# Other order of units, an expert's products moved forward, and a divided last addition in a soft mixture of experts

### Which function is being tuned?

```python
x = layernorm(x)                                        # [b, n, d], b = 4 on a core
se = layernorm(slot_embeds) * scale                     # [16 experts, 64 slots, 128]
logits = einsum('bnd,esd->bnes', x, se)
dispatch = softmax(logits, axis=1)                      # over tokens
combine = softmax(logits.reshape(B, N, 16 * 64), -1)    # over all slots
slots = einsum('bnd,bnes->besd', x, dispatch)
gate = gelu(einsum('besd,edf->besf', slots, Wg) + bg)   # f = 256
up = einsum('besd,edf->besf', slots, Wu) + bu
eout = einsum('besf,efo->beso', gate * up, Wd) + bd
y = einsum('bns,bso->bno', combine, eout)               # out = x_in + y
```

### Which lines change?

The units run in another order, so that the second half of sequences 2 and 3 come last: the first half of the slots is then complete two units before the end. In the last unit the gate products of expert 0 are put between `shift_tokens` and `turn_parts`, and its up products between `turn_parts` and `spread_sums`. The down products of the last expert go to a PSUM bank that a gate product used before, and don't wait for the bias addition of expert 14. At the end VectorE adds the halves of all sequences first and inverts the sums; for sequences 0 and 1 ScalarE then multiplies by the inverse and GpSimd adds the residual, and VectorE does both for sequences 2 and 3.

```diff
-        UNITS = 2 * NSEQ
+        ORDER = ((0, 0), (0, 1), (1, 0), (1, 1), (2, 0), (3, 0), (2, 1), (3, 1))
+        UNITS = len(ORDER)
...
-            b, h = divmod(u, 2)
+            b, h = ORDER[u]
...
+        def down_at(e):
+
+            return down_bank[e % 2] if e < E1 - 1 else gate_bank[(e - 1) % 2][:, 0:EC]
...
+                    if b < NSEQ // 2:
+                        sync.wait_ge(s["yadd_first"], 2 * b + 2)
+                    else:
+                        sync.wait_ge(s["yadd"], 2 * b + 2 - NSEQ)
...
+                for i in range(NSEQ):
+                    pool.wait_ge(s["divided"], i + 1)
+                    p.tensor_tensor(part(X, i), part(X, i), weighted[:, i * EW:i * EW + P], ALU.add).then_inc(s["yadd_first"], 1)
...
+                def hidden_half(e, n):
+                    bank, done = ((gate_bank[e % 2], "gate_ps"), (up_bank[e % 2], "up_ps"))[n]
+                    pe.wait_ge(s["slT"], UNITS - 2 if e < E1 // 2 else UNITS)
+                    pe.wait_ge(s["w_low"], 2 * e + n + 1)
+                    weights = high_at(e, n), of_expert(w_low[n], e)
+                    for f in range(FC1):
+                        last = product(nc, bank[:, f * EC:(f + 1) * EC], cut(weights, f * P, P), cut(slT, e * EC, EC))
+                    last.then_inc(s[done], 1)
...
+                shift_tokens(UNITS - 1)
+                pe.wait_ge(wloaded, 48)
+                pe.wait_ge(s["CT"], 2 * (UNITS - 1))
+                hidden_half(0, 0)
+                turn_parts(UNITS - 1)
+                hidden_half(0, 1)
+                spread_sums(UNITS - 1)
+                shift_slots(UNITS - 1)
+                slots(UNITS - 1)
...
-                    if e:
+                    if 0 < e < E1 - 1:
                         pe.wait_ge(s["eo"], 2 * e)
...
-                pe.wait_ge(wloaded, 48)
-
-                gate_up(0)
                 pe.wait_ge(s["D"], UNITS)
                 gate_up(1)
...
+                for i in range(NSEQ):
+                    act.wait_ge(s["rt"], i // 2 + 1)
+                    values = weighted[:, i * EW:i * EW + P]
+                    a.activation(values, values, ACT.Identity, scale=rt[:, i:i + 1]).then_inc(s["divided"], 1)
...
-                    if b:
-                        add_sequence(b - 1)
-                add_sequence(NSEQ - 1)
+                    invert_sums(b)
+                for b in range(NSEQ // 2, NSEQ):
+                    add_sequence(b)
```

More of the change, by code:

```diff
@@ L1586, in slots_of @@
         def slots_of(part, u):
-            b, h = divmod(u, 2)
+            b, h = ORDER[u]
             return part[:, :].rearrange("p (e b s) -> p b e s", e=E1, b=NSEQ)[:, b, h * E1 // 2:(h + 1) * E1 // 2]
         names = ("padz xng xn1 xn xT_ps xTh xTr xT lT_ps nmn mt lS_ps nmx zs shift rz_ps rz part rows_ps rows "
-                 "max_split max_part max_rows_ps max_rows D_ps CT_ps D CT sl_ps slots slots_high slT early_high w_high w_low gate_ps up_ps gelu h dn_ps bias sums eo y_ps en0 en half_added both rt yadd")
+                 "max_split max_part max_rows_ps max_rows D_ps CT_ps D CT sl_ps slots slots_high slT early_high w_high w_low gate_ps up_ps gelu h dn_ps bias sums eo y_ps en0 en half_added both rt divided yadd yadd_first")
         s = {n: sem(n) for n in names.split()}
@@ L1623, in _ @@
                 for b in range(NSEQ):
-                    sync.wait_ge(s["yadd"], 2 * b + 2)
+                    if b < NSEQ // 2:
+                        sync.wait_ge(s["yadd_first"], 2 * b + 2)
+                    else:
+                        sync.wait_ge(s["yadd"], 2 * b + 2 - NSEQ)
                     sync.dma_start(out[b * SEQ:(b + 1) * SEQ, :].rearrange("(t p) d -> p t d", p=P),
@@ L1923, in slots @@
                             turn_maxima(u + 1)
-                        last = mm(slots_bank[:, :], part(xn, 2 * b + t), DD[:, t * SLOTS + h * 512:t * SLOTS + (h + 1) * 512], start=t == 0, stop=t == 1)
+                        last = mm(slots_bank[:, :], part(xn, 2 * b + t), DD[:, t * SLOTS + u % 2 * 512:t * SLOTS + (u % 2 + 1) * 512], start=t == 0, stop=t == 1)
                     last.then_inc(s["sl_ps"], 1)
@@ L1993, in _, with gate_up @@
                 slots(0)
-                for u in range(1, UNITS):
+                def hidden_half(e, n):
[6 more added lines that the diff above has]
+                    last.then_inc(s[done], 1)
+                def gate_up(e):
+                    if e >= 2:
+                        pe.wait_ge(s["h"], e - 1)
+                    for n in range(2):
+                        hidden_half(e, n)
+                for u in range(1, UNITS - 1):
                     shift_tokens(u)
-                    if u + 1 < UNITS:
-                        slot_logits(u + 1, 0)
+                    slot_logits(u + 1, 0)
                     if u == TURN:
@@ L2000, in _ @@
                     turn_parts(u)
-                    if u + 1 < UNITS:
-                        slot_logits(u + 1, 1)
+                    slot_logits(u + 1, 1)
                     spread_sums(u)
                     shift_slots(u)
-                    if u + 1 < UNITS:
-                        token_logits(u + 1)
+                    token_logits(u + 1)
                     slots(u)
[L2009 to L2019, removed]
+                shift_tokens(UNITS - 1)
[7 more added lines that the diff above has]
+                slots(UNITS - 1)
                 def down(e):
                     pe.wait_ge(s["h"], e + 1)
-                    if e:
+                    if 0 < e < E1 - 1:
                         pe.wait_ge(s["eo"], 2 * e)
@@ L2027, in down @@
                         for f in range(FC1):
-                            last = mm(down_bank[e % 2][:, c * P:(c + 1) * P], part(hh[e % 2], f * NSEQ // 2 + c), part(W[2], e * FC1 + f), start=f == 0, stop=f == FC1 - 1)
+                            last = mm(down_at(e)[:, c * P:(c + 1) * P], part(hh[e % 2], f * NSEQ // 2 + c), part(W[2], e * FC1 + f), start=f == 0, stop=f == FC1 - 1)
                     last.then_inc(s["dn_ps"], 1)
@@ L2446, in add_tokens, with invert_sums @@
                     v.scalar_tensor_tensor(both, y_tile(i, EW), by_half(en)[:, i, 1:2], both, ALU.mult, ALU.add).then_inc(s["both"], 1)
-                def add_sequence(b):
+                def invert_sums(b):
                     sums = weighted[:, :].rearrange("p (t w) -> p t w", w=EW)[:, 2 * b:2 * b + 2, P]
@@ L2451, in add_sequence @@
                     v.reciprocal(rt[:, 2 * b:2 * b + 2], sums).then_inc(s["rt"], 1)
+                def add_sequence(b):
                     dve.wait_ge(s["rt"], b + 1)
@@ L2476, in expert_out @@
                         to = eo[k % 2][e % 2 * S1:(e % 2 + 1) * S1].rearrange("p (c o d) -> p o c d", c=NSEQ // 2, o=2)[:, odd, :, 0:P]
-                        v.tensor_tensor(to, tile3(down_bank[e % 2][at], NSEQ // 2), over(bd[:, e * D:(e + 1) * D], NSEQ // 2)[at], ALU.add).then_inc(s["eo"], 1)
+                        v.tensor_tensor(to, tile3(down_at(e)[at], NSEQ // 2), over(bd[:, e * D:(e + 1) * D], NSEQ // 2)[at], ALU.add).then_inc(s["eo"], 1)
                 hidden(0)
```

### What does the profiler show before the change?

How to read it: one execution, slowest core, us unless ns; L and a number is a source line. 1 busy time by engine, 2 the same in 40 slices (tenths; PEclk the granted TensorE clock), 3 DMA queues, 4 the chain that set the end, 5 groups by cost and what they waited for, 6 DMA issues and landing times.

```text
span 375.3 us, 6088 instructions; the slowest of 8 cores (372.6 to 375.3 us)
## 1 busy us (share of the span) xinstructions
PE 350.3 (93%) x2067; PEld 275.5 (73%) x2067; DVE 259.9 (69%) x621; ACT 224.9 (60%) x462; POOL 183.5 (49%) x219
## 2 busy tenths in 40 slices
PE   6899899999999999999999889988999998999983
PEld 2535376777777777878788769877677776999982
DVE  5675789999968736556777776555877874745555
ACT  3888978677879666697643550215488675444310
POOL 2003455668768677767782323412347574635300
PEclk9999999999999999999999999999999998999997
DMA  6792283000000000000000598000300000000001
GB/s 157 175 256 60 57 249 98 0 0 3 1 1 2 0 0 2 1 1 2 0 0 2 126 301 243 4 2 1 113 2 3 0 2 0 3 2 0 2 2 56
DMA packets 18942, 18.07 MB, mean 48 GB/s; under 512 B 2720, under 2 KB 15360, under 8 KB 18784
## 3 DMA queue, kind: packets, MB, share of 16 engines
q1 hardware_dynamic: 18768, 17.62, 17.2%
q10 hardware_dynamic: 144, 0.07, 0.1%
HBM read 17.15 MB, written 0.52 MB: 47 GB/s over the span
## 4 chain that ended last, share of the span: by engine, by line
PE 61%; DVE 16%; ACT 4%; issue 4%; POOL 2%; POOLq 0%; DVEq 0%; ACTq 0%
PE bank L132 7%; PE bank L134 7%; PE bank L133 7%; PE bank L1924 4%; PE bank L2028 4%; PE bank L2044 4%; PE bank L1737 3%; PE bank L1044 2%; PE bank L1046 2%; PE bank L1045 2%; DVE m_hs L1356 2%; PE bank L1845 2%; PE bank L1748 2%; PE bank L1847 1%; PE bank L1846 1%
## 5 line engine op out<-in xcount | busy, mean ns | idle before, releaser
L1221 POOL TENSOR_TENSOR m_hT_low<-m_hs,m_hT_high 128x512 fp32r<-128x512 f32 x63 | 85.4, 1360 | 42.0 <-ACT m_hT_high L1148 41.9
L1356 DVE TENSOR_TENSOR m_hs<-m_hs,bank 128x512 f32<-128x512 f32 x64 | 43.5, 682 | 34.9 <-ACT m_hs L1142 23.2
L1148 ACT CAST m_hT_high<-m_hs 128x512 fp32r<-128x512 f32 x64 | 39.6, 618 | 16.1 <-DVE m_hs L1356 16.1
L1142 ACT ACTIVATE m_hs<-bank 128x512 f32<-128x512 f32 x64 | 38.3, 599 | 11.0 <-PE bank L134 10.8
L2193 ACT ACTIVATE second_work<-bank,kept_bg 128x256 f32<-128x256 f32 x32 | 13.4, 471 | 27.3 <-PE bank L134 27.3
L2463 DVE SCALAR_TENSOR_TENSOR second_work<-bank,kept_bu,second_work 128x256 f32<-128x256 f32 x32 | 14.0, 479 | 18.7 <-ACT second_work L2193 18.5
L1044 PE MATMUL bank<-m_hT_high,down_high 128*128 128x512 f32 x60 | 23.9, 399 | 0.2 <-DVE stage L1364 0.2
L1045 PE MATMUL bank<-m_hT_low,down_high 128*128 128x512 f32 x60 | 23.6, 393 | 0.0
L1046 PE MATMUL bank<-m_hT_high,down_low 128*128 128x512 f32 x60 | 23.5, 392 | 0.0
L2028 PE MATMUL bank<-wd,second_work 128*128 128x128 f32 x128 | 17.0, 276 | 1.1 <-DVE second_work L2477 1.1
L1924 PE MATMUL bank<-first_work,XN 128*128 128x512 f32 x32 | 17.4, 654 | 0.4 <-DVE l_rz L2297 0.4
(11 more groups left out here) (560 smaller groups left out, 1091.9 us busy)
## 6 DMA issues: line engine op xcount, KB each, us to landing
stage<-in_w_gate_dram SPq DMA_DIRECT2D x8, 256.0 KB, 5.2
stage<-in_w_up_dram SPq DMA_DIRECT2D x8, 256.0 KB, 5.6
stage<-in_w_down_dram SPq DMA_DIRECT2D x8, 256.0 KB, 7.4
wg<-in_Wg_dram SPq DMA_DIRECT2D x1, 2048.0 KB, 13.0
wu<-in_Wu_dram SPq DMA_DIRECT2D x1, 2048.0 KB, 18.7
second_work<-in_bd_dram SPq DMA_DIRECT2D x1, 1024.0 KB, 5.5
const<-in_const_dram SPq DMA_DIRECT2D x1, 704.0 KB, 7.3
se<-in_slots_dram SPq DMA_DIRECT2D x1, 512.0 KB, 8.4
```

Source lines behind the costliest of these rows:

```text
L1142: nc.scalar.activation(hs[m % DEPTH][:, :], gate_bank[m % 2][:, :], ACT.Silu).then_inc(s["silu"], 1)
L1148: nc.scalar.copy(hT[m % DEPTH][0][:, :], hu[m % DEPTH]).then_inc(s["hh"], 1)
L1221: nc.gpsimd.tensor_tensor(hT[m % DEPTH][1][:, :], hu[m % DEPTH], hT[m % DEPTH][0][:, :].bitcast(F32), ALU.subtract).then_inc(s["h"], 1)
L1356: v.tensor_tensor(hu[m % DEPTH], hs[m % DEPTH][:, :], up_bank[m % 2][:, :], ALU.mult).then_inc(s["hu"], 1)
```

### How fast was the old version?

| | |
|---|---|
| median of 3 runs | 376.74 us (376.57 to 377.02) |
| time of the profiled execution | 377.12 us |
| its span on the slowest core, core 6 | 375.3 us |
| spans of cores 0 to 7 | 375.1, 375.2, 373.3, 373.6, 372.6, 373.4, 375.3, 375.0 us |
| granted clock in 312 to 316 us, cores 0, 1, 6, 7 | 0.57, 0.58, 0.60, 0.57 |
| granted clock in 312 to 316 us, cores 2, 3, 4, 5 | 1.00 each |
| TensorE matmul, busy | 350.3 us, 93% of the span |
| VectorE, ScalarE, GpSimd, busy | 69%, 60%, 49% of the span |
| TensorE busy in 320 to 361 us | 41.00 of 41 us |

### What happened to the run time?

Change in run time: -0.85%.

The changed kernel takes 373.32 us (median of 5 runs, 373.10 at best), the one before 376.74 us: the ratio is 0.9915, with a 95% interval from 0.9896 to 0.9934. That is 3.4 us less, against 3.0 forecast.

The account below looks back on a forecast made before the run. TensorE is never idle from 320 to 361 us, so only the expert stretch's two ends and what follows can gain: 1.6 + 0.8 + 0.6 = 3.0 us off 376.74, about 373.8 us, between 372.7 and 375.3.

Parts of the forecast that it names:

- expert 0's products would keep the clock up: Last unit's waits: moved products fill most, so full clock there and a dispatch product some 1.5 us shorter than 3.36.
- The three terms: Savings at the experts' start, the last expert's down products and the final additions: 1.6, 0.8 and 0.6 us.
- The start: Start of the experts: first down products near 317.1 instead of 318.70 us, 1.6 us won; 1.3 if the clock falls.
- The step that failed: Last unit, ahead of expert 0's gelu: moved products push the unit, and so ScalarE's table load, back by about 0.25 us.
- The bank: Last expert: down products, no longer waiting for expert 14's bias addition, start near 363.25 instead of 364.08 us; 0.8 us won.
- The tail: Final additions: four updates leave VectorE, 1.2 us less; inversions waiting on additions give some 0.5 back; net 0.6 us.
- The rival: Pause before first down products drops the clock, 1.7 us a fall; tail wins nothing: 378.0 us; over 0.2% slower: 0.04.

Follow-up runs that it names:

- the first four experiments: New start alone, twelve useless added products, new bank alone, new tail alone, each against the kernel before on one chip: ratios 0.9999, 0.9982, 0.9991, 0.9973.

### Why was the prediction right?

**The main cause.** Three savings add up on every core, and a fall of TensorE's clock near 312 us, which struck four of eight cores in the profiled run before, is gone. With only the final additions divided among three engines, a core without a fall took 372.15 us instead of 373.2 (1.05 us); with only the last expert's down products in another bank 372.4 us (0.8 us); with only the start changed 372.9 us (0.3 us); together they are 2.15 us. With all three, on another chip, it took 371.0 us instead of 373.3, 2.3 us in all. The rest of the measured 3.4 us, a little over 1 us, is put down to the clock. The time is that of the slowest of eight cores; in the kernel before this was, in the middle run beside the first four experiments, a core of 374.9 us, by its span one with a fall, and in three of the four runs of the changed kernel one of 371.3 to 371.5 us, without a fall.

**The forecast that expert 0's products would keep the clock up held.** In the profiled run of the kernel before, four of eight cores stood near 0.57 from 312 to 316 us; after the change all eight stood at 1.00. It is the filled waits that do it: with twelve extra products of the same shapes in the old last unit, which save nothing and cost 0.25 us, 4 of 60 cores had a fall, late or early, instead of 57 of 220. Over all kernels with these waits filled it was 14 of 180 cores, over all with the waits open 127 of 464. The profiled runs show where: of 30 cores with the waits open six had the fall at 312 us, of 30 with the waits filled none had. The Trainium skill, in "TensorE: Matmul & The Clock Gate", Part 1, has the two levels of 1.2 and 2.4 GHz set by how busy the array has been; the granted clocks of 0.50 and 1.00 in the rows below agree with these levels.

**What stays is an early fall that the prediction didn't see.** In the changed kernel's profiled run two cores fell, not at 312 us but at 11 us, where TensorE waits for the first normalized input. It isn't of the change's making: with the new bank and tail but the old start, one core of six fell there too. Timelines of TensorE and busy times with the granted clock, first core 2 with 2.69 us of waiting, then core 3 without:

```profile
9.75 0.44 PE L732 MATMUL bank<-const,XN 128*128 128x128 f32 x2 [2.69 <-DVE XN L223]
...
12.00:14.00 2.00, 2.00 (x6) 1.35 (x5) 1.73 (x12) 1.74 (x4) 0.00 (x0) 0.50 0.90 290
```

```profile
8.07 0.73 PE L732 MATMUL bank<-const,XN 128*128 128x128 f32 x4
...
12.00:14.00 2.00, 2.00 (x8) 1.08 (x7) 1.62 (x10) 1.97 (x4) 0.00 (x0) 1.00 0.85 238
```

The wait alone doesn't decide it. Over the profiled runs four cores fell here, after waits of 2.63 to 3.01 us, and five others kept the full clock after waits of 2.63 to 2.76 us; no core with a shorter wait fell. What decides between them stays open.

A run with such a core takes 374.4 to 374.8 us instead of 373.1 to 373.3. If 8% of cores have a fall, and independently of each other (which is assumed), a run of eight has one with a chance of 1 - 0.92^8, about one half, and three of six runs of the changed kernel did. At 27% of the cores it is 1 - 0.73^8, over nine in ten: so the kernel before nearly always shows a fall in its time (21 of 22 runs did). This also says why the start alone gained nothing in the time (ratio 0.9999): its saving of 0.3 us was there on the cores without a fall, and one core with a fall in each of the three runs, in the profiled one an early fall, hid it.

**The total owes something to luck.** The three terms, on a core that had the late fall, come to 1.97 + 0.8 + 1.05 = 3.8 us, against 3.0 forecast; the time fell by 3.4. The sum speaks of one core, and the time goes from the slowest of eight to the slowest of eight, which without a fall is still 0.2 to 0.4 us above the median core of 371.1 us. The forecast of 373.8 us itself lies between the two kinds of run. That the median is one of the quick kind is the draw: three of four runs were, and on another chip both runs had a fall and took 374.4 and 374.8 us against 377.1 before, which is 2.5 us less.

**The start was a little undersized.** It was forecast that the first down products would come 1.6 us earlier on a core that had had the fall; it was 1.97 us (8.11 us after the last maxima instead of 10.08). The step that failed is the 0.25 us by which the moved products were to delay ScalarE's table load. They do delay the selection products and the copy of the sums by 0.25 us, but the table load starts no later: 4.83 us after the maxima (314.76 - 309.93) against 4.85 (313.47 - 308.62). What stands between is a tiny VectorE operation that ends when a GpSimd operation does, whenever it starts. The other 0.1 us or so is that the gelu starts 0.11 us after the small instruction behind the table load has started (316.16 and 316.05), and not after its end. Timelines of core 6 before, of core 2 after, and of core 4 with the start changed alone:

```profile
311.70 1.27 POOL L1686 TENSOR_TENSOR spread_parts<-l_slots_now,l_slots_high 128x512 fp32r<-128x512 f32 x1
...
312.17 0.82 DVE L2428 TENSOR_TENSOR l_mt<-l_nmn 128x8 f32<-128x8 f32 x1
```

```profile
312.99 1.26 POOL L1694 TENSOR_TENSOR spread_parts<-l_slots_now,l_slots_high 128x512 fp32r<-128x512 f32 x1
...
313.73 0.55 DVE L2449 TENSOR_TENSOR l_mt<-l_nmn 128x8 f32<-128x8 f32 x1
```

```profile
311.25 1.26 POOL L1691 TENSOR_TENSOR spread_parts<-l_slots_now,l_slots_high 128x512 fp32r<-128x512 f32 x1
...
312.15 0.38 DVE L2439 TENSOR_TENSOR l_mt<-l_nmn 128x8 f32<-128x8 f32 x1
```

Eight columns take 0.82, 0.55 and 0.38 us; all end 0.02 to 0.03 us after GpSimd's operation, and the delay is swallowed. In the last of the three GpSimd's operation came 0.17 us earlier after the maxima, and the table load with it (4.65 us after them). That this is the cause is read from the traces and wasn't tried by a run. The Trainium skill, in "SBUF — State Buffer", "SBUF: two separate sides", says that a VectorE operation with two inputs in SBUF and a GpSimd operation that reads SBUF take their shared pair of ports by an exclusive lock for a whole instruction; these rows agree. On a core without a fall the start is worth little: from the copy of the maxima to the first down products 8.11 us instead of 8.40, since the gelu of expert 0 has to wait for its table either way. The 8.40 us are those of core 4 of the kernel before:

```profile
307.62 0.22 DVE L2338 COPY l_max_rows<-bank 96x128 bf16<-96x128 bf16 x1 [0.22 <-PE bank L1884]
...
316.02 1.08 PE L2028 MATMUL bank<-wd,second_work 128*128 128x128 f32 x8
```

**The bank was right.** For the last expert's down products in a bank of their own 0.8 us were forecast; TensorE's wait ahead of them went from 1.11 to 0.24 us, and the core's span by 0.8 us with this edit alone.

**The tail was undersized.** The forecast took 1.2 us for the four updates that leave VectorE and gave some 0.5 back for inversions that wait on the additions just ahead of them; it put 0.6 net, where its own terms give 0.7. Four updates do take about that (1.12 us for the four that stay); of what was to be given back little came. VectorE's part took 3.98 us instead of 5.07, so 1.09 us were won, and a sequence of two additions and an inversion follows the one before by 0.7 us (366.52, then 367.25, then 367.96): the next additions start 0.08 us after the inversion has (367.25 and 367.17).

**The rival did not come.** The forecast's way to a slower kernel had TensorE's new pause before the first down products bring the clock down. The pause is there, 0.71 us ahead of these products, and no core of the changed kernel's profiled run fell there. The forecast range from 372.7 to 375.3 us held the median and also both kinds of run.

### What carries over to other kernels?

When the time is that of the slowest of eight cores, a fall of the clock that strikes one core in four decides nearly every run, and one that strikes one in thirteen every second run: look at the granted clock of every core in every stretch before pricing a change on one of them. Short waits in the last turn of a pipelined loop can be filled with the next stage's work, and the order of the loop can be chosen so that its inputs are ready; what this buys may be the clock as much as the work. Small savings at the end of the chain add one by one, but each of them alone can drown in the slowest core, so read them from the spans of cores without a fall.

### What did the runs show of the hardware?

- TensorE's clock fell after waits that were each under half a microsecond. From 308.0 to 312.4 us of the kernel before it was busy for 3.04 of 4.40 us on core 6, and four of eight cores then stood near 0.57. The four others had the same waits (busy 2.66 to 2.98 of 4.00 us from 308 to 312, the fallen ones 2.67 to 3.04) and kept 1.00, so the waits make the fall possible and don't settle it. With the added products TensorE was busy for 3.57 to 4.00 of these 4.00 us, and no core of that profiled run fell.
- A fall went with a span about 1.8 us longer: in the profiled run before, the four cores that fell at 312 us took 375.15 us in the median, the four others 373.35. The early fall, with the wait for input that it goes with, made 2.0 us: 372.75 against 370.7 us in the profiled run after.
- A VectorE operation on eight columns took 0.38, 0.55 and 0.82 us next to a GpSimd operation of 1.26 to 1.27 us, and its like on sixteen columns right behind it 0.17 to 0.18 us.
